# Decoder layer: the cross-attention's key projection moves into the self-attention, its values go through DRAM

## The chip, the core and the metric

The kernel runs on one core of one Trainium2 chip. Its time is the device time of one execution in microseconds (us). The engines are TensorE (PE; PEld is its weight load), VectorE (DVE), ScalarE (ACT), GpSimd (POOL) and SyncE (SP), which here only issues DMAs. Each runs its own instructions in order and waits on semaphores for the others.

## The reference, cut to what matters

`x` is 8 x 128 x 512 (1024 tokens of width 512 in 8 blocks of 128), `ctx` has the same shape. Post-norm decoder layer, all in float32:

```python
x = layernorm(x + self_attention(x, w_qkv, w_o))      # 32 heads of 16, 8 KV heads, RoPE, causal
K = (ctx @ Wk.T)                                        # 1024 tokens x 8 groups x 128
V = (ctx @ Wv.T)                                        # 1024 tokens x 8 groups x 128
Q = (x @ Wq.T)                                          # 32 heads of 128, 4 per group
x = layernorm(x + softmax(causal(Q K.T / sqrt(128))) V @ Wd.T)
h = silu(x @ W1.T) * (x @ W3.T)                         # 1792 wide, W = base + mean|w - base| * sign(w - base)
x = layernorm(x + h @ W2.T)
```

Attention is inside a block of 128 tokens, so there are 8 independent blocks.

## The kernel before

Products that need float32 precision are split: an operand is rounded to float32r (`_h`, on ACT or DVE), the remainder `_l` is a subtraction (on DVE or POOL), and `split_product` (L364 to L366) adds h*h, h*l and l*h in PSUM: three matmuls for one. PSUM is eight banks of 128 x 512.

**Stage 1, keys and values of the context.** SP loads `Wk` and `Wv` in eight pieces of 128 x 1024 (`wkv_r`) and the context in two halves (`cT_r`); ACT rounds, DVE subtracts. PE first computes the keys of the first half for all eight groups at once, k outermost, so that each arriving piece of the contraction is used by eight banks; then 8 value tiles, 8 key tiles of the second half and 8 value tiles, each 12 matmuls of 512 columns. Keys are copied by ACT (`key_out`) to `kT`, values by DVE (`value_out`) to `vv`; both stay in SBUF. That is 16 key tiles and 16 value tiles, 192 matmuls each. Between the last value tiles stand the first block's `project_qkv` and `turn_block`.

**Stage 2, self-attention.** `self_iteration(b, ...)` handles block b in eight slots g = 0 to 7 of four heads each. The slots are a software pipeline written out by hand, the same on every engine. In slot g, PE computes the scores of slot g+2 (`self_scores`, L488; float32, two passes of 512 columns), then transposes the normalised probabilities of slot g (`turn_probs`, L496). Between lie: DVE masks and takes the maximum of slot g+2 (`mask_and_max`, L1179, L1183), ACT the exponentials of slot g+1 (`exps`, L807), DVE the reciprocal (L1189), POOL the normalisation (`normalise`, L982). Each slot has an extra: `self_values` (L506) in slots 0 and 4, the output product `self_out` (L517, L519) in slots 1 and 5, and for block b+1 the projection `project_qkv` in slot 2, after which DVE applies RoPE (`rope`, L1144) and POOL adds (`rope_sums`, L1000). Then `turn_block(b+1, j)` (L479, L480) in slots 4, 5, 6 and 0 transposes queries and keys of four heads into bank j % 2, ACT copies the queries (`block_out`, L802) after its `turn_probs` copy (`self_turned`, L816), and DVE spreads the keys block-diagonally (`block_diagonal`, L1170). `turn_block(j)` waits for the copies of j-2, since the bank alternates. Blocks 1 to 6 run in a hardware loop; blocks 0 and 7 are written out. In block 0, ACT and DVE also prepare `wo` (`wo_round`, `wo_rest`), one of eight pieces in each slot. In block 7, the slots also hold the start of the cross-attention (`wq_round`, `xn_round`, `values_split`).

**Stage 3, cross-attention.** `cross_iteration(g)` for eight groups of eight blocks; a slot is one block. Every slot has the transposes, `cross_out` of the slot before (12 matmuls), `cross_values` (3), `cross_scores` and one `q_tile` (12) of the next group. DVE splits the values of the next group with two operations of 128 x 128 in every slot (`values_split`, L1221 and L1223). Slot 0 of a group also splits `wd` (`wd_round`, `wd_rest`, L1324).

**Stage 4, feed-forward**, is not touched except for the wait in front of its first load.

## Time and profile before

| | |
|---|---|
| median of 3 runs | 1072.56 us (1071.39 to 1073.95) |
| span of the profiled execution | 1074.7 us |
| PE busy | 1004.3 us (93%) |
| DVE, ACT, POOL busy | 719.3, 486.8, 328.9 us |
| chain that ended last | PE 77%, issue 7%, DVE 7%, POOL 4% |
| mean granted TensorE clock | 0.986 of full speed |

Busy time of PE counts the modelled end of each matmul, so a stretch of 25.2 us with 22.5 us busy holds more idle time than the difference. The start of one matmul to the start of the next is the better measure of a dense stretch. A figure such as 0.90 in the PEclk column is a mean of the two levels of the clock, 1.2 and 2.4 GHz.

### The profile page before, as it was taken

Reading aid. Unit: us, or ns where it says so; the run is one execution under the profiler, and the core shown is the slowest. Engines: PE = TensorE matmul, PEld = TensorE weight load, DVE = VectorE, ACT = ScalarE, POOL = GpSimd, SP = SyncE. Lnnn points to the kernel's source line nnn. Section 1 sums busy time; section 2 is a strip of 40 time slices with the busy share of each in tenths; the row PEclk is TensorE's granted clock in tenths of the full one; section 3 lists DMA queues with packets and bytes.
Section 4 is the critical chain, followed back from the end, with each engine's and each line's share of the span. In section 5 each row is a group of like instructions: output and inputs, shape, how many; then the busy total and the mean of one; then the engine's idle time right before and its main releaser. Section 6 shows DMA issues by size and latency. Waiting matters only on the chain.

```text
span 1074.7 us, 17760 instructions
## 1 busy us (share of the span) xinstructions
PE 1004.3 (93%) x4850; PEld 792.2 (74%) x4850; DVE 719.3 (67%) x2407; ACT 486.8 (45%) x1527; POOL 328.9 (31%) x292
## 2 busy tenths in 40 slices
PE   7999688888878999999999999999998899999995
PEld 5877445555546888888888888888876788888884
DVE  4205778888884757666675857676668767776645
ACT  4211877777764445453534444444454222212213
POOL 0000344444451424333242433334135402212002
PEclk9999889999999999999999999999999999999998
DMA  7012200000002323232322414141403322223002
GB/s 229 14 32 68 69 30 20 20 20 20 29 31 74 118 64 119 59 119 64 93 88 63 117 54 127 44 127 54 147 1 118 117 79 79 94 101 117 0 0 78
DMA packets 67732, 77.74 MB, mean 72 GB/s; under 512 B 4336, under 2 KB 47472, under 8 KB 67696
## 3 DMA queue, kind: packets, MB, share of 16 engines
q1 hardware_dynamic: 67696, 77.31, 22.7%
q8 instruction: 17, 0.28, 0.1%
q14 instruction: 19, 0.16, 0.0%
HBM read 75.19 MB, written 2.10 MB: 72 GB/s over the span
## 4 chain that ended last, share of the span: by engine, by line
PE 77%; issue 7%; DVE 7%; POOL 4%; ACT 2%; DMA 1%; DVEq 0%; POOLq 0%; SPq 0%; ACTq 0%
PE bank L364 22%; PE bank L366 21%; PE bank L365 21%; PE bank L588 5%; POOL prob L982 3%; PE bank L598 2%; PE bank L488 2%; PE bank L496 2%; DVE prob L1179 1%; POOL q_tok L1000 1%; DVE wd_l L1324 1%; DVE pT_l L1329 1%; PE bank L517 1%; ACT prob L807 1%; PE bank L519 1%
## 5 line engine op out<-in xcount | busy, mean ns | idle before, releaser
L982 POOL TENSOR_TENSOR prob<-prob,rinv 128x512 f32<-128x512 f32 x128 | 138.1, 1079 | 228.5 <-DVE rinv L1189 228.5
L807 ACT ACTIVATE prob<-prob,nbias 128x128 f32<-128x128 f32 x512 | 198.4, 394 | 21.0 <-DVE nbias L1183 20.9
L1179 DVE CUSTOM_DVE_ANT_0 prob<-bank,consts 128x128 f32<-128x128 f32 x512 | 117.7, 286 | 0.6 <-issue 0.6
L778 ACT ACTIVATE qc<-bank 128x512 f32<-128x512 f32 x64 | 38.3, 598 | 172.6 <-PE bank L366 172.5
L364 PE MATMUL bank<-xnT_h,wq_h 128*128 128x512 f32 x256 | 105.9, 414 | 2.1 <-ACT xnT_h L763 1.5
L364 PE MATMUL bank<-wd_h,aT_h 128*128 128x512 f32 x256 | 106.5, 416 | 0.9 <-DVE aT_l L1334 0.5
L366 PE MATMUL bank<-xnT_h,wq_l 128*128 128x512 f32 x256 | 100.6, 393 | 0.0
L366 PE MATMUL bank<-wd_h,aT_l 128*128 128x512 f32 x256 | 100.5, 393 | 0.0
L365 PE MATMUL bank<-xnT_l,wq_h 128*128 128x512 f32 x256 | 100.4, 392 | 0.0
L365 PE MATMUL bank<-wd_l,aT_h 128*128 128x512 f32 x256 | 100.0, 390 | 0.0
L807 ACT ACTIVATION_READ_ACCUMULATOR prob<-prob,nbias 128x1 f32 x512 | 98.6, 193 | 0.0
L364 PE MATMUL bank<-x2T_h,w_h 128*128 128x512 f32 x224 | 88.6, 396 | 3.8 <-issue 2.7
L1049 POOL TENSOR_TENSOR fd<-fw,fm 128x1024 f32<-128x1024 f32 x21 | 51.6, 2471 | 129.6 <-DVE wf L1356 129.6
L1329 DVE TENSOR_TENSOR pT_l<-bank,pT_h 128x512 fp32r<-128x512 f32 x64 | 44.1, 690 | 66.8 <-ACT pT_h L884 66.8
L366 PE MATMUL bank<-x2T_h,w_l 128*128 128x512 f32 x224 | 87.7, 392 | 0.0
L365 PE MATMUL bank<-x2T_l,w_h 128*128 128x512 f32 x224 | 87.7, 391 | 0.0
L1010 POOL TENSOR_TENSOR cw<-cw,cm 128x384 f32<-128x384 f32 x56 | 58.0, 1035 | 86.4 <-DMA cm<-fm_dram 86.4
L890 ACT ACTIVATE aT_h<-bank 128x512 fp32r<-128x512 f32 x64 | 38.2, 597 | 90.1 <-PE bank L366 90.1
L949 ACT ACTIVATE silu<-bank 128x512 f32<-128x512 f32 x28 | 16.8, 598 | 124.1 <-PE bank L366 124.1
L588 PEld LDWEIGHTS bank<-kT,qc 128*128 128x128 f32 x512 | 66.7, 191 | 4.9
L992 POOL TENSOR_TENSOR wq_l<-wq_r,wq_h 128x512 fp32r<-128x512 f32 x32 | 41.1, 1285 | 91.8 <-DVE wq_h L1213 91.8
L1334 DVE TENSOR_TENSOR aT_l<-bank,aT_h 128x512 fp32r<-128x512 f32 x64 | 44.3, 692 | 36.1 <-ACT aT_h L890 35.3
(140 smaller groups left out, 2363.7 us busy)
## 6 DMA issues: line engine op xcount, KB each, us to landing
cw<-fw_dram SPq DMA_DIRECT2D x56, 192.0 KB, 2.7
cm<-fm_dram SPq DMA_DIRECT2D x56, 192.0 KB, 2.9
fw<-fw_dram SPq DMA_DIRECT2D x21, 512.0 KB, 3.6
fm<-fm_dram SPq DMA_DIRECT2D x21, 512.0 KB, 4.5
wq_r<-wq_dram SPq DMA_DIRECT2D x32, 256.0 KB, 2.9
wd_r<-wd_dram SPq DMA_DIRECT2D x32, 256.0 KB, 3.4
wkv_r<-wkv_dram SPq DMA_DIRECT2D x8, 512.0 KB, 3.3
cT_r<-ctxT_dram SPq DMA_DIRECT2D x8, 256.0 KB, 5.5
```

The source lines that it names most:

```text
L364: pe.matmul(out, lh, rh, start=first, stop=False)
L365: pe.matmul(out, lh, rl, start=False, stop=False)
L366: return pe.matmul(out, ll, rh, start=False, stop=last)
L588: mm = pe.matmul(bank[1 + b % 2][:, bass.ts(e, P)], qc[:, e, bass.ts(b, P)], kT[:, g, bass.ts(b, P)], start=(e == 0), stop=(e == NE - 1), ...
L807: a = act.activation(prob[:, i, e, :], prob[:, i, e, :], ACT.Exp, bias=nbias[:, i, e:e + 1], scale=scale, accum_out=rsum[:, i, e:e + 1])
L982: pool.tensor_tensor(prob[:, i], prob[:, i], bcast(rinv[:, i, :], P, True), ALU.mult)\
L992: pool.tensor_tensor(wq_l[:, e, :, :].rearrange("p k d -> p (k d)"), wq_r[:, e % 2, :], wq_h[:, e, :, :].rearrange("p k d -> p (k d)").bit ...
L1010: pool.tensor_tensor(cw[:, :, :], cw[:, :, :], cm[:, :, :], ALU.subtract).then_inc(co_sub, 1)
L1049: pool.tensor_tensor(fd[:, m % 2, :], fw[:, m, :], fm[:, m, :], ALU.subtract).then_inc(fd_ready, 1)
L1179: m = dve.tensor_tensor_reduce(prob[:, i, e, :], score_bank[:, bass.ts(e, P)], cmask, 1.0, -3.4e38, ALU.add, ALU.max, rmax[:, i, e:e + 1])
L1329: dve.tensor_tensor(pT_l[:, :], bank[3 + b % 2][:, :], pT_h[:, :].bitcast(F32), ALU.subtract)\
L1334: dve.tensor_tensor(aT_l[:, b % 2, :], bank[5][:, :], aT_h[:, b % 2, :].bitcast(F32), ALU.subtract).then_inc(aT_l_ready, 1)
```

## The change

- Stage 1 holds only the value tiles: one pass over 8 tiles with k outermost, then 8 single tiles. The key tiles are gone from there.
- The values are no longer kept in SBUF. `value_out` copies a tile to one of four buffers `v_st`, `spill` writes it to a DRAM scratch `v_scratch` (512 bytes per partition and group), and `v_load` reads a group back as 128 x 1024 in two halves. `v_round` (ACT) and `v_rest` (DVE) split a group in four operations of 128 x 512, where `values_split` took sixteen of 128 x 128.
- The keys of group g are computed in `key_part(g, h, k)`, three matmuls each, eight parts per group, placed in slots 0 and 3 to 6 of the self-attention's iterations. Each group has its own load `wk_load`, rounding `wk_round` (ACT) and remainder `wk_rest` (POOL), and two copies `key_out`.
- The keys need banks 7 and 0. `turn_block` therefore uses columns 256 to 511 of bank 1 for all j, and waits for the copies of j-1. `project_qkv` is split into `project_kv` (slot 1, bank 1) and `project_q` (slot 2, bank 0). `self_out(b, 0)` moves from slot 5 to slot 7, with two buffers for `oT_h` and `oT_l`.
- All of `wo` is prepared before block 0, between the value copies. The residual comes in one load of `x` into `xs` instead of one load per block.
- The loop over blocks 1 to 6 is written out on PE, ACT, POOL, DVE and SP.
- The first feed-forward load waits for the last `q_tile` instead of the last value split.

The core of the diff:

```diff
+            def spill(t):
+                b, n = t // 2, t % 2
+                sp.wait_ge(v_copied, t + 1)
+                sp.dma_start(v_d[4 * n:4 * n + 4, :, b, :].rearrange("g p d -> p g d"),
+                             v_st[:, t % 4, :].rearrange("p (g d) -> p g d", g=4)).then_inc(v_out[t % 4], 16)
...
+            for t in range(2 * NB):
+                spill(t)
+                if t % 2 == 1 and t // 2 + 2 < 2 * NE:
+                    wo_load(t // 2 + 2)
...
+            sp.dma_start(xs[:, :, :], x_d.rearrange("b p m -> p b m")).then_inc(res_in, 16)
+            wk_load(1)
+            for b in range(2, NB):
                 x_load(b)
-                res_load(b - 1)
...
+                wk_load(b)
...
+            def v_load(g, h):
+
+                if counted(2 * (g - 1) + h + 1):
+                    sp.wait_ge(vg_ready, 2 * (g - 1) + h + 1)
+                rows = slice(4 * h, 4 * h + 4)
+                sp.dma_start(v_r[:, rows, :], v_d[g][:, rows, :]).then_inc(v_in[h], 16)
+
...
+            def key_part(g, h, k):
+
+                if k == 0:
+                    pe.wait_ge(wk_h_ready, g + 1)
+                    pe.wait_ge(wk_l_ready, g + 1)
+                    if h == 1:
+                        pe.wait_ge(rope_ready, g + 1)
+                    elif g == 0:
+                        pe.wait_ge(v_copied, 16)
+                    elif g == 1:
+                        pe.wait_ge(k_copied, 1)
+                    else:
+                        pe.wait_ge(y_done, g - 1)
+                mm = split_product(bank[0 if h else 7][:, :], wk_h[:, k, :], wk_l[:, k, :],
+                                   cT_h[h][:, k, :], cT_l[h][:, k, :], k == 0, k == KT - 1)
+                if k == KT - 1:
+                    mm.then_inc(k_done, 1)
 
...
-                pe.transpose(bank[j % 2][:, 0:P], q_tok[:, bass.ts(j, P)], ident)
-                pe.transpose(bank[j % 2][:, P:2 * P], k_rep[:, bass.ts(j, P)], ident).then_inc(blkT_ready, 1)
+                if 4 * b + j > 0:
+                    pe.wait_ge(qT_ready, 4 * b + j)
+                    pe.wait_ge(bd_ready, 4 * b + j)
+                pe.transpose(bank[1][:, 2 * P:3 * P], q_tok[:, bass.ts(j, P)], ident)
+                pe.transpose(bank[1][:, 3 * P:4 * P], k_rep[:, bass.ts(j, P)], ident).then_inc(blkT_ready, 1)
...
                         self_scores(b + 1, g - 6)
-                    if g == 0 and not first:
-                        self_values(b - 1, 1)
+                    if g == 0:
+                        if first:
+                            key_part(0, 1, 1)
+                        else:
+                            self_values(b - 1, 1)
+                            key_part(b, 1, 3)
+                            turn_block(b, 3)
+                    if g == 1:
+                        if first:
+                            key_part(0, 1, 2)
+                            key_part(0, 1, 3)
+                        else:
+                            self_out(b - 1, 1)
+                        if not last:
+                            project_kv(b + 1)
+                    if g == 2 and not last:
+                        project_q(b + 1, 0, 2)
+                    if g == 3 and not (first or last):
+                        key_part(b + 1, 0, 0)
+                        key_part(b + 1, 0, 1)
                     if g == 4:
                         self_values(b, 0)
...
+                    if 4 <= g <= 6 and not last:
+                        turn_block(b + 1, g - 4)
+                    if first:
+                        for h, k in {4: ((0, 0), (0, 1)), 5: ((0, 2), (0, 3)), 6: ((1, 0), (1, 1)),
+                                     7: ((1, 2),)}.get(g, ()):
+                            key_part(1, h, k)
+                    elif not last:
+                        for h, k in {4: ((0, 2),), 5: ((0, 3), (1, 0)), 6: ((1, 1), (1, 2))}.get(g, ()):
+                            key_part(b + 1, h, k)
+                    if g == 7:
+                        self_out(b, 0)
                     turn_probs(s, g)
-                    if g == 5:
-                        self_out(b, 0)
-                    if not last:
-                        if g == 2:
-                            project_qkv(b + 1, 2, 8)
-                    if g == 0 and not first:
-                        turn_block(b, 3)
...
-            project_qkv(0, 0, 8)
-            value_tile(1, 5)
-            value_tile(1, 6)
+            project_kv(0)
+            project_q(0, 0, KT)
+            value_tile(13)
+            value_tile(14)
             pe.wait_ge(consts_in, 16)
             turn_block(0, 0)
+            value_tile(15)
             turn_block(0, 1)
-            value_tile(1, 7)
             self_scores(0, 0)
             self_scores(0, 1)
+            key_part(0, 0, 0)
+            key_part(0, 0, 1)
             turn_block(0, 2)
+            key_part(0, 0, 2)
+            key_part(0, 0, 3)
             turn_block(0, 3)
...
+            key_part(0, 1, 0)
+            for b in range(NB):
...
+            def wk_round(g):
+                act.wait_ge(wk_in, 16 * (g + 1))
+                if g > 0:
+                    act.wait_ge(k_done, 2 * g)
+                act.activation(wk_h[:, :, :], wk_r[:, :, :], ACT.Copy).then_inc(wk_h_ready, 1)
...
                     self_turned(b, g)
-                    if g == 0 and not last:
-                        x_round(b + 1)
-                    if not last:
-                        if g == 4:
-                            block_out(b + 1, 0)
-                        if g == 5:
-                            block_out(b + 1, 1)
-                        if g == 6:
-                            block_out(b + 1, 2)
-                    if g == 0 and not first:
-                        block_out(b, 3)
-                    if first:
-                        wo_round(g)
+                    if g == 0:
+                        if first:
+                            key_out(0, 0)
+                        else:
+                            block_out(b, 3)
+                            key_out(b, 1)
+                    if g == 1:
+                        if first:
+                            key_out(0, 1)
+                        if not last:
+                            wk_round(b + 1)
+                    if 4 <= g <= 6 and not last:
+                        block_out(b + 1, g - 4)
+                    if g == 5 and b + 2 < NB:
+                        x_round(b + 2)
+                    if g == 6 and not last:
+                        key_out(b + 1, 0)
...
+            for c in range(2 * NE):
+                wo_round(c)
...
+            x_round(1)
+            for i in range(4):
+                act.wait_ge(v_out[i], 64)
+            for b in range(NB):
+                self_iteration(b)
...
+                    if b == 1 and not first:
+                        v_round(g, 1)
+                    if b == 4 and not last:
+                        v_round(g + 1, 0)
...
+            def value_out(t):
+                dve.wait_ge(v_ready, t + 1)
+                if t >= 4:
+                    dve.wait_ge(v_out[t % 4], 16 * (t // 4))
+                dve.tensor_copy(v_st[:, t % 4, :], bank[t % 8][:, :]).then_inc(v_copied, 1)
...
-                dve.tensor_tensor(bd[:, j, :, :], bcast(bank[j % 2][:, P:2 * P], 8, False),
+                dve.tensor_tensor(bd[:, j, :, :], bcast(bank[1][:, 3 * P:4 * P], 8, False),
...
-            def values_split(g, b, first):
-                s = 8 * g + b
-                if not first:
-                    dve.wait_ge(cross_pv, s - 7)
-                src = vv[:, b, bass.ts(g, P)]
-                dve.tensor_copy(vg_h[:, b, :], src).then_inc(vg_h_ready, 1)
-                dve.wait_ge(vg_h_ready, s + 1)
-                dve.tensor_tensor(vg_l[:, b, :], src, vg_h[:, b, :].bitcast(F32), ALU.subtract)\
-                   .then_inc(vg_ready, 1)
...
-            value_out(1, 4)
+            for c in range(6):
+                value_out(2 * c)
+                value_out(2 * c + 1)
+                wo_rest(c)
+            value_out(12)
...
+            value_out(13)
+            wo_rest(6)
+            value_out(14)
             block_diagonal(0, 0)
+            value_out(15)
             block_diagonal(0, 1)
-            value_out(1, 7)
...
+                    if b == 2 and not first:
+                        v_rest(g, 1)
                     if not last:
                         if b < NE:
                             wq_round(g + 1, b, False)
-                        values_split(g + 1, b, False)
+                        if b == 5:
+                            v_rest(g + 1, 0)
```

What the table of slots gives on PE, in slots 5 and 6 of an iteration of the loop. The order of before, from the scores of slot 7 on (the names are as above; `bd` and `qT` are the spread keys and copied queries, an L496 row is `turn_probs`):

```order
555 L488 MATMUL bank<-bd,qT 128x512 [waits masked]
556 L479 MATMUL bank<-consts,q_tok 128x128 [waits qT_ready,bd_ready,k_rep_ready,qk_ready]
557 L480 MATMUL bank<-consts,k_rep 128x128
558 L496 MATMUL bank<-consts,prob 128x128 [waits pT_copied,norm_done]
559 L496 MATMUL bank<-consts,prob 128x128 x3
560 L512 REGISTER_ALU
561 L517 MATMUL bank<-wo_s,oT_h 128x512 [waits y_done,wo_ready,oT_l_ready]
```

The same place in the changed kernel:

```order
702 L521 MATMUL bank<-bd,qT 128x512 [waits masked,bd_ready,qT_ready]
703 L512 MATMUL bank<-consts,q_tok 128x128 [waits qT_ready,bd_ready,k_rep_ready,qk_ready]
704 L513 MATMUL bank<-consts,k_rep 128x128
705 L392 MATMUL bank<-cT_h,wk_h 128x512
706 L393 MATMUL bank<-cT_l,wk_h 128x512
707 L394 MATMUL bank<-cT_h,wk_l 128x512
708 L392 MATMUL bank<-cT_h,wk_h 128x512 [waits rope_ready,wk_l_ready,wk_h_ready]
709 L393 MATMUL bank<-cT_l,wk_h 128x512
710 L394 MATMUL bank<-cT_h,wk_l 128x512
711 L529 MATMUL bank<-consts,prob 128x128 [waits pT_copied,norm_done]
712 L529 MATMUL bank<-consts,prob 128x128 x3
713 L521 MATMUL bank<-bd,qT 128x512 [waits masked,bd_ready,qT_ready]
```

Six key matmuls stand between the block's transposes and those of the probabilities, where nothing stood, and the output product that followed is gone from this slot.

On DVE, from slot 0 to slot 1 of a group in the cross-attention, before (`wd_l` of L1324 is the last of four, `pT_l` of L1329 belongs to slot 1):

```order
621 L1324 TENSOR_TENSOR wd_l<-wd_r,wd_h 128x512 [waits wd_h_ready]
622 L1210 ISA
623 L1212 REGISTER_ALU [waits wq_in0]
624 L1213 CAST wq_h<-wq_r 128x512 [waits q_ready]
625 L1219 ISA
626 L1221 ISA [waits cross_pv]
627 L1221 COPY vg_h<-vv 128x128
628 L1222 REGISTER_ALU
629 L1223 TENSOR_TENSOR vg_l<-vv,vg_h 128x128 [waits vg_h_ready]
630 L1328 REGISTER_ALU
631 L1329 TENSOR_TENSOR pT_l<-bank,pT_h 128x512 [waits pT_h_ready]
```

And in the changed kernel:

```order
1110 L1395 TENSOR_TENSOR wd_l<-wd_r,wd_h 128x512 [waits wd_h_ready]
1111 L1294 ISA
1112 L1296 REGISTER_ALU [waits wq_in0]
1113 L1297 CAST wq_h<-wq_r 128x512 [waits q_ready]
1114 L1399 REGISTER_ALU
1115 L1400 TENSOR_TENSOR pT_l<-bank,pT_h 128x512 [waits pT_h_ready]
```

The value split between the cast of `wq_h` and `pT_l` is gone.

## Rows read from the trace of the kernel before

**Rows 1.** Busy time by stretch: us, each engine, PEclk, DMA share, GB/s.

```profile
0.00:106.52 106.52, 97.43 (x420) 79.31 (x421) 35.42 (x59) 28.11 (x40) 3.27 (x6) 1.00 0.26 83
106.52:139.22 32.70, 22.11 (x96) 13.83 (x95) 24.68 (x111) 28.41 (x100) 11.23 (x10) 0.90 0.24 74
139.22:168.01 28.79, 25.21 (x114) 14.85 (x113) 23.25 (x119) 20.65 (x81) 12.52 (x11) 0.88 0.06 20
168.01:294.14 126.13, 112.47 (x561) 68.64 (x561) 104.84 (x549) 97.39 (x395) 60.48 (x55) 1.00 0.07 23
294.14:348.24 54.10, 44.38 (x223) 30.97 (x222) 34.10 (x149) 31.13 (x104) 16.82 (x16) 0.97 0.17 52
348.24:408.40 60.16, 60.16 (x315) 50.98 (x314) 38.67 (x151) 25.67 (x88) 22.44 (x21) 1.00 0.29 88
408.40:774.00 365.60, 361.92 (x1875) 304.42 (x1874) 247.19 (x911) 166.53 (x552) 128.38 (x120) 1.00 0.29 87
```

**Rows 2.** Timeline of PE, the matmul after the first pass: start, us, instruction.

```profile
32.14 0.39 PE L364 MATMUL bank<-wv_h,cT_h 128*128 128x512 f32 x1
```

**Rows 3.** The tile `wqkv_r`: its four loads, from issue to landing.

```profile
DMA to landing us min/median/max: 3.2/3.7/4.9
```

**Rows 4.** Chain of waits in time, within one iteration: start, us, what.

```profile
219.67 0.99 PE bank L506 x8
...
221.25 0.11 PE bank L479
...
221.47 0.86 PE bank L488 x2
222.33 0.36 PE bank L517
...
222.93 0.23 PE bank L517
...
224.32 0.44 PE bank L496 x4
...
228.82 0.12 PE bank L364
```

**Rows 5.** Timeline of all engines, from the projection's end to slot 4.

```profile
205.04 0.69 DVE L1144 TENSOR_TENSOR rope<-bank,consts 128x512 f32<-128x512 f32 x1 [1.30 <-PE bank L366]
...
209.28 0.30 PE L479 MATMUL bank<-consts,q_tok 128*128 128x128 f32 x1 [1.13 <-POOL q_tok L1000]
...
210.13 0.66 PE L496 MATMUL bank<-consts,prob 128*128 128x128 f32 x4 [0.44 <-POOL prob L982]
...
210.82 0.60 ACT L816 ACTIVATE pT<-bank 128x512 f32<-128x512 f32 x1
...
211.32 0.27 ACT L802 ACTIVATE qT<-bank 128x128 f32<-128x128 f32 x1
...
211.62 1.23 DVE L1170 TENSOR_TENSOR bd<-bank,consts 128x1024 f32<-128x1024 f32 x1 [0.21 <-ACT qT L802]
```

**Rows 6.** Timeline of all engines in block 7: two waits, on DVE and PE.

```profile
308.51 0.43 DVE L1213 CAST wq_h<-wq_r 128x512 fp32r<-128x512 f32 x1 [1.71 <-DMA wq_r<-wq_dram]
...
317.17 1.00 PE L496 MATMUL bank<-consts,prob 128*128 128x128 f32 x4 [2.37 <-POOL prob L982]
```

**Rows 7.** Timeline of all engines at a group boundary, slots 0 and 1.

```profile
413.25 0.42 DVE L1213 CAST wq_h<-wq_r 128x512 fp32r<-128x512 f32 x1
...
413.75 1.29 POOL L992 TENSOR_TENSOR wq_l<-wq_r,wq_h 128x512 fp32r<-128x512 f32 x1 [5.14 <-DVE wq_h L1213]
...
413.85 1.35 DVE L1223 TENSOR_TENSOR vg_l<-vv,vg_h 128x128 fp32r<-128x128 f32 x1
...
415.12 0.68 DVE L1329 TENSOR_TENSOR pT_l<-bank,pT_h 128x512 fp32r<-128x512 f32 x1
```

**Rows 8.** Line L1223: count, durations in ns min/median/max.

```profile
L1223 DVE TENSOR_TENSOR vg_l<-vv,vg_h x64: 291/293/1351, 313.6 to 769.1; 128x128 fp32r<-128x128 f32 x64
```

**Rows 9.** Timeline of PE in block 0: the gap ahead of slow matmuls.

```profile
126.96 0.45 PE L479 MATMUL bank<-consts,q_tok 128*128 128x128 f32 x1 [2.92 <-issue]
```

More of the change, by code:

```diff
@@ L219, in decoder_layer @@
         wd_h_ready, wd_l_ready, wd_used = sem("wd_h_ready"), sem("wd_l_ready"), sem("wd_used")
+        v_in = [sem(f"v_in{i}") for i in range(2)]
         vg_h_ready, vg_ready = sem("vg_h_ready"), sem("vg_ready")
@@ L543, in self_iteration @@
-                    if g == 1 and not first:
-                        self_out(b - 1, 1)
-                    turn_probs(s, g)
-                    if g == 5:
-                        self_out(b, 0)
-                    if not last:
-                        if g == 2:
-                            project_qkv(b + 1, 2, 8)
-                    if g == 0 and not first:
-                        turn_block(b, 3)
+                    if 4 <= g <= 6 and not last:
+                        turn_block(b + 1, g - 4)
@@ L553, in self_iteration @@
+                    turn_probs(s, g)
+                    if g == 2 and not last:
+                        project_q(b + 1, 2, KT)
                     if last and 2 <= g <= 5:
@@ L862, in _ @@
             block_out(0, 3)
-            self_iteration(0, True, False)
-            with act.Fori(1, NB - 1) as b:
-                self_iteration(b, False, False)
-            self_iteration(NB - 1, False, True)
+            x_round(1)
+            for i in range(4):
+                act.wait_ge(v_out[i], 64)
+            for b in range(NB):
+                self_iteration(b)
             q_out(0, 1, True, 1)
@@ L1010, in co_subtract, with wk_rest, self_iteration @@
                 pool.tensor_tensor(cw[:, :, :], cw[:, :, :], cm[:, :, :], ALU.subtract).then_inc(co_sub, 1)
-            def self_iteration(b, first, last):
+            def wk_rest(g):
+                pool.wait_ge(wk_h_ready, g + 1)
+                pool.tensor_tensor(wk_l[:, :, :], wk_r[:, :, :], wk_h[:, :, :].bitcast(F32), ALU.subtract)\
+                    .then_inc(wk_l_ready, 1)
+            def self_iteration(b):
+                first, last = b == 0, b == NB - 1
                 for g in range(8):
@@ L1015, in self_iteration @@
                         normalise(slot_of(b, g) + 1, (g + 1) % 4)
+                    if g == 1 and not last:
+                        wk_rest(b + 1)
                     if g == 2 and not first:
@@ L1019, in self_iteration @@
                         wq_rest(0, g - 1)
-                    if g == 0 and not last:
-                        x_rest(b + 1)
                     if g == 2 and not last:
                         rope_sums(b + 1)
+                    if g == 5 and b + 2 < NB:
+                        x_rest(b + 2)
             pool.wait_ge(consts_in, 16)
             x_rest(0)
+            wk_rest(0)
             rope_sums(0)
             normalise(0, 0)
-            self_iteration(0, True, False)
-            with pool.Fori(1, NB - 1) as b:
-                self_iteration(b, False, False)
-            self_iteration(NB - 1, False, True)
+            x_rest(1)
+            for b in range(NB):
+                self_iteration(b)
             def w13_rest(c):
@@ L1312, in _ @@
             values_twice(0)
-            self_iteration(0, True, False)
-            with dve.Fori(1, NB - 1) as b:
-                self_iteration(b, False, False)
-            self_iteration(NB - 1, False, True)
+            wo_rest(7)
+            for b in range(NB):
+                self_iteration(b)
             heads_rest(NB - 1, 1)
```

388 lines of the change are left out of this document (181 added, 207 removed).

## The prediction

> **What bounds the kernel now.** I read the busy time by stretch first, since the change touches stages with different limits. [rows 1] Its stretches are cut at the first score matmul of block 0 (106.52), of block 1 (139.22), of block 2 (168.01), of block 7 (294.14), at the steady cross-attention (348.24) and at two group boundaries. PE is busy nearly all the time in stage 1 (0 to 106.52) and in the cross-attention (348 to 774), and has room only in the self-attention. There the loop's blocks take 126.13 / 5 = 25.2 us each, block 0 takes 32.7 and block 1 28.8, the last two at a mean clock of 0.90 and 0.88. So the question is what 192 key matmuls cost inside those iterations, where they cost their full price in stage 1.
>
> Then the chain of waits within one iteration gives PE's prices, start to start. [rows 4] Scores of a slot 0.86, transposes of probabilities 0.44, `self_values` 0.99, a 512-column matmul 0.23, a 256-column one 0.12, a 128-column transpose 0.11, and the first split or output matmul after a float32 one 0.36 instead of 0.23. One iteration before holds 8 x 0.86 + 8 x 0.44 + 2 x 0.99 + 8 x 0.11 + 16 x 0.23 + 12 x 0.23 + 12 x 0.12 = 21.2 us, and about 0.4 for switches. Of 25.2 us some 3.6 are idle. A block's share of keys is 24 x 0.23 = 5.5 us. It doesn't fit: the gaps can take two thirds of it, and the rest lengthens the iteration.
>
> **Stage 1.** The first pass is the same 96 matmuls, with `wv` for `wk`, and ends at 32.14. [rows 2] Next is value tile 8, which waits for the first value copy, and DVE now does that only after the four `wqkv` remainders. Their loads are issued at once instead of after the value tiles. They queue on SP behind the second half of the context, which waits for the remainders of the first, so I estimate the first two to be split by about 25. The third and fourth then land 3.7 later [rows 3] and need about 0.9 each on ACT and DVE (768 columns, where 512 take 0.60 and 0.68 [rows 5, 7]), so the first copy is ready near 31, before PE needs it. With the longest landing, 4.9, it is ready near 33, and PE waits 1. I take 0. After that: five tiles, 60 x 0.23 = 13.7; projection of block 0, 12 x 0.23 + 12 x 0.12 = 4.2; three tiles 8.2; four `turn_block`, 0.9; two scores, 1.7; five key parts, 15 x 0.23 = 3.5. The sum from 32.1 is 64.3. The waits for `bd` before the third and fourth `turn_block` I put at 1, between 0 and 3. Block 0 starts at 65.3 instead of 106.5: **-41.2**.
>
> What hides there: the spills. A tile takes PE 2.7 us and there are four `v_st` buffers, so a spill may take up to some 8 us before it delays a copy; the landings shown take 3.2 to 4.9 [rows 3]. The eight `wo` pieces need two ACT operations and one DVE operation of 512 columns each, 1.2 and 0.7 us beside tiles of 2.7. The 2 MB load of `x` has `wk_load(1)` queued behind it on SP; the first needs it in slot 1 of block 0, some 10 us after it is issued. I take nothing for these, and 3 us if that cover is thin.
>
> **Block 0.** PE's work is scores 6.9, transposes 3.5, `self_values` 1.0, three `turn_block` 0.7, one `self_out` 1.9, projection 4.2, ten key parts 6.9, switches 1: 26.1. Add the waits of the next paragraph, 2.8, and 1.1 for RoPE's chain before slot 4, which has no key part ahead of it in block 0. So 30 us, where it took 32.7 with the `wo` work on ACT. **-2.7**.
>
> **Blocks 1 to 6.** PE's work is 21.2 + 5.5 and nine switches of 0.13, 27.8 us. The change also adds a wait. `turn_block(j)` waits for the copies of j-1, and ACT's `block_out` comes after the copy of this slot's transposed probabilities. In slot 4 the transposes start at 210.13, and `bd` is done at 211.62 + 1.23 = 212.85. PE is past the transposes and the next scores after 0.44 + 0.86, at 211.43. [rows 5] Before, the next `turn_block` needed only j-2 and went ahead. Now PE waits 1.4 us, and nothing can pass it: the key parts of that slot stand behind it in PE's queue, and the transposes too. [rows 5] The same holds from slot 5 to 6, since there the key parts are again ahead of the transposes. From slot 6 to 0 there is enough work between. That is 2.8 us an iteration. RoPE's chain, 4.3 us from the projection's end (RoPE starts at 205.04) to slot 4's `turn_block` at 209.28 [rows 5], is covered by scores, two key parts, transposes, scores and values, 4.5 us. DVE needs 104.84 / 5 = 21.0 us and ACT 19.5 per iteration [rows 1], ACT 1.7 more for three copies, so neither is the bound; POOL gets 1.3 more for `wk_rest`. The iteration is 27.8 + 2.8 = 30.6, instead of 25.2: 5 x 5.4 = +27 for blocks 2 to 6, and +1.8 for block 1, which loses its slow clock. **+28.8**. The bounds: 27.8 if the wait is hidden, and 25.2 + 5.5 + 2.8 = 33.5 if no key matmul fills an old gap.
>
> A value remainder of 0.29 us took 1.35 while POOL's `wq_l` ran. [rows 7, 8] The new `wk_rest`, 1.3 us on POOL like `wq_l`, could do the same to one DVE operation per iteration: at most 1.06, or 7 us in all. I add none, since DVE reads PSUM in most of slots 1 and 2. By the Trainium skill, "SBUF — State Buffer", section "SBUF: two separate sides", DVE and GpSimd share a port pair as an exclusive lock, which also binds a DVE operation with two SBUF inputs against a GpSimd one that reads SBUF; by that rule, the trace agrees, and the sum would be up to 7 us more if the two met every time.
>
> **Block 7 to the cross-attention.** DVE's wait of 1.71 for `wq_r` goes, as its load no longer waits behind the residual's, and the value splits of slots 4 and 5 go, some 2 us. But PE's gap of 2.37 before slot 6's transposes [rows 6] also loses `self_out(7, 0)` as filler, and one key part is added. I take **-2**, between -5 and +2.
>
> **Cross-attention.** The first group takes 60.16 us, the next six 365.6 / 6 = 60.9. [rows 1] At the boundary `pT_l` starts at 415.12, behind the value split that waited for POOL until then; without it, `pT_l` starts after the cast, near 413.7. [rows 7] That is 1.4 earlier, more than the 0.8 that the boundary costs. Seven boundaries: **-5.6**, between -6 and 0. The two new operations of 0.7 on DVE and on ACT are in slots 1, 2, 4 and 5, where both have room. What is late next is PE itself, which has no gap in a slot. The later feed-forward load is hidden by two slots of 7.5 us, and costs a landing if it isn't; I take 0.
>
> **The sum.** -41.2 - 2.7 + 28.8 - 2 - 5.6 = -22.7. The profiled span of 1074.7 becomes 1052. It lies 2.1 above the median of the runs, 1072.56, so the median becomes **1050**.
>
> **Rivals.** *A, the wait is hidden*: DVE and ACT are quicker in straight code and the `bd` chain ends as PE arrives. That is 7 x 2.8 less, 1030. For it speaks that register instructions of the loop vanish; against it, that 1.23 of the 2.7 us are one DVE operation.
>
> *B, the keys fill nothing*: the old gaps sit where `turn_block` and the normalisation are waited for, not where the key parts stand, and each iteration takes 33.5. That is 7 x 2.9 more, 1070, or about 1062 if half of it. For it: three of eight slots get no part. Against it: slots 3 to 5, where the long waits were, do.
>
> *C, slower than before: the clock falls.* PE's matmuls took 0.45 instead of 0.30 right after a gap of 2.92 in block 0 [rows 9], and the mean clock was 0.90 and 0.88 in blocks 0 and 1 [rows 1], the lower of the levels 1.2 and 2.4 GHz for part of the time. If the new waits let it fall, PE's 7 x 27.8 = 195 us go at half speed for a share of them; from a share of 12% the gain of 22.7 is gone, and at a quarter the time is 1050 + 49 = 1099. Against it: the clock stood at 1.00 through blocks 2 to 6 with gaps of 3.6 us an iteration, and the new waits are 1.4 each. By the Trainium skill, "TensorE: Matmul & The Clock Gate", section "What's actually happening", the throttled level is the default and activity releases it. By that rule, the trace agrees so far, and denser work is on the safe side.
>
> **How the numbers follow.** The forecast, 1042 to 1057, 0.47; A, 1028 to 1041, 0.2; B, 1058 to 1069, 0.2; within 0.2% of before, which is about what a measurement of this kernel can tell from no change, 0.03; C, 0.1. The range of 8 in 10 reaches from 1032 to 1066. Faster 0.87, same 0.03, slower 0.1.
>
> **What would show it.** Block 0's first scores near 65; six blocks of 30.6 us; on PE two waits of 1.4 for `bd` ahead of the transposes of `q_tok` in slots 5 and 6; a clock of 1.00 in them; group boundaries like the other slots. Wrong it would be if the value copies hold up PE before 65, if the iteration is under 29 or over 32, or if the clock column falls there.

## The result: 1.1% to 1.4% faster, half to two thirds of the gain forecast

The first comparison gave 1062.24 us (1057.39 to 1063.13, five executions) against 1073.95 (1071.39 to 1074.31), a ratio of 0.9893 with an interval of 0.9872 to 0.9915. Two later ones of the same two kernels gave 0.9859 (0.9833 to 0.9885) and 0.9885 (0.9865 to 0.9905). The forecast was 22.7 us less; the medians show 11.7, 15.0 and 12.7 less. The profiled executions, with spans of 1074.7 and 1055.6, show 19.1. Both differences need an answer: 3.6 us between the sum and the two traces, and 4 to 7 between the traces and the medians.

**The profile after.** First the busy time by stretch, cut at the same events as [rows 1]; blocks 1 to 6 are the third and fourth row. Columns as there.

```profile
0.00:66.62 66.62, 56.97 (x244) 45.90 (x245) 37.87 (x73) 28.49 (x48) 5.74 (x8) 1.00 0.70 214
66.62:96.75 30.13, 26.09 (x126) 17.33 (x125) 20.04 (x103) 20.43 (x81) 13.39 (x13) 1.00 0.18 67
96.75:127.93 31.18, 27.69 (x139) 18.02 (x138) 21.21 (x110) 20.78 (x82) 13.39 (x13) 1.00 0.06 18
127.93:283.86 155.93, 138.47 (x682) 90.09 (x681) 106.10 (x550) 103.34 (x409) 65.18 (x60) 1.00 0.05 16
283.86:335.70 51.84, 43.19 (x226) 30.39 (x225) 29.51 (x127) 32.20 (x107) 16.62 (x16) 1.00 0.18 59
335.70:395.74 60.04, 60.04 (x314) 50.82 (x313) 31.52 (x136) 26.19 (x89) 22.13 (x21) 1.00 0.32 97
395.74:755.89 360.15, 360.15 (x1873) 304.87 (x1872) 206.36 (x827) 172.75 (x564) 127.28 (x120) 1.00 0.32 94
755.89:1055.60 299.71, 279.49 (x1260) 228.21 (x1258) 212.19 (x369) 89.46 (x168) 74.04 (x55) 0.99 0.23 81
```

The clock is 1.00 in blocks 0 and 1, where it was 0.90 and 0.88. Each group of the cross-attention takes 60.03, with PE busy all the time, where the first took 60.16 and the next six 60.93 each. Against [rows 1] this gives the account of the span:

| stretch | before | after | difference | forecast |
|---|---|---|---|---|
| to block 0's first scores | 106.5 | 66.6 | -39.9 | -41.2 |
| block 0 | 32.7 | 30.1 | -2.6 | -2.7 |
| blocks 1 to 6 | 154.9 | 187.1 | +32.2 | +28.8 |
| block 7 to the cross-attention | 54.1 | 51.8 | -2.3 | -2 |
| seven groups | 425.8 | 420.2 | -5.6 | -5.6 |
| the rest | 300.7 | 299.7 | -1.0 | 0 |
| span | 1074.7 | 1055.6 | -19.1 | -22.7 |

Next, one iteration: the timeline of the kernel after from slot 4 of one block to slot 7. Columns: start, duration, engine, line, operation, and in brackets the idle time before it with what ended it. It answers to [rows 5].

```profile
239.93 0.60 ACT L874 ACTIVATE pT<-bank 128x512 f32<-128x512 f32 x1 [0.18 <-PE bank L529]
240.42 0.27 ACT L860 ACTIVATE qT<-bank 128x128 f32<-128x128 f32 x1
240.72 1.23 DVE L1254 TENSOR_TENSOR bd<-bank,consts 128x1024 f32<-128x1024 f32 x1 [0.25 <-ACT qT L860]
242.10 0.30 PE L512 MATMUL bank<-consts,q_tok 128*128 128x128 f32 x1 [1.35 <-DVE bd L1254]
...
246.54 0.30 PE L512 MATMUL bank<-consts,q_tok 128*128 128x128 f32 x1 [1.34 <-DVE bd L1254]
...
248.81 0.60 ACT L874 ACTIVATE pT<-bank 128x512 f32<-128x512 f32 x1 [1.62 <-PE bank L529]
249.30 0.27 ACT L860 ACTIVATE qT<-bank 128x128 f32<-128x128 f32 x1
249.46 0.60 ACT L803 ACTIVATE kT<-bank 128x512 f32<-128x512 f32 x1
...
250.31 0.47 PE L552 MATMUL bank<-wo_s,oT_h 128*128 128x512 f32 x1 [0.68 <-ACT kT L803]
```

The two waits for `bd` are where the prediction put them and as long (1.35 and 1.34, forecast 1.4). The last line is one it didn't have. `self_out(b, 0)` in slot 7 writes bank 7, which holds the first half of the new keys until ACT has copied it (L803). That copy stands last in ACT's slot 6, and PE waits 0.68 for it. The waits of PE in blocks 2 to 6 (total, number, longest) are these two kinds and no other, so nothing on PE's path waits for the new `wk_rest`, for which the prediction had allowed up to 7 us:

```profile
PE bank L512 <- DVE bd L1254: 13.4, 10, 1.3
PE bank L552 <- ACT kT L803: 3.4, 5, 0.7
```

The same view of the kernel before, over five iterations, has short waits of another kind: the probabilities and the transposed queries came late.

```profile
PE bank L496 <- POOL prob L982: 7.6, 13, 1.0
PE bank L479 <- POOL q_tok L1000: 5.6, 5, 1.1
```

In stage 1, PE waits for the first value copy, which the prediction had put at 0, since two landings of the `wqkv` pieces took 5.61 and 4.66 us and not 3.7. They are pieces of the chain that ended last (start, duration, what):

```profile
17.30 5.61 DMA wqkv_r<-wqkv_dram
...
25.75 4.66 DMA wqkv_r<-wqkv_dram
```

In PE's timeline the wait for the copy and a later one for `bd` read:

```profile
33.02 0.47 PE L392 MATMUL bank<-wv_h,cT_h 128*128 128x512 f32 x1 [0.95 <-DVE v_st L1196]
...
65.67 0.30 PE L512 MATMUL bank<-consts,q_tok 128*128 128x128 f32 x1 [1.24 <-DVE bd L1254]
```

### The profile page after: what moved, and what is told of

Read it like the earlier page. It is cut to its first block, busy times and chain, and to the rows that moved or that the text cites. A ratio compares the mean times of both kernels' runs of the same rounds, so it can differ in the third digit from the quotient of the medians.

```text
span 1055.6 us, 17197 instructions
## 1 busy us (share of the span) xinstructions
PE 992.1 (94%) x4850; PEld 785.6 (74%) x4850; DVE 664.8 (63%) x2291; ACT 493.6 (47%) x1547; POOL 337.8 (32%) x300
## 4 chain that ended last, share of the span: by engine, by line
PE 84%; DVE 6%; issue 4%; ACT 2%; DMA 2%; POOL 1%; SPq 0%; ACTq 0%; POOLq 0%; DVEq 0%
PE bank L392 22%; PE bank L394 22%; PE bank L393 22%; PE bank L640 5%; PE bank L521 3%; PE bank L529 2%; PE bank L650 2%; DVE bd L1254 2%; PE bank L552 1%; PE bank L539 1%; PE bank L554 1%; DMA wqkv_r<-wqkv_dram 1%; PE bank L512 1%; ACT qT L860 1%; DMA wv_r<-wv_dram 1%
## 5 line engine op out<-in xcount | busy, mean ns | idle before, releaser
L874 ACT ACTIVATE pT<-bank 128x512 f32<-128x512 f32 x64 | 38.2, 596 | 72.8 <-PE bank L529 72.5
L1065 POOL TENSOR_TENSOR wq_l<-wq_r,wq_h 128x512 fp32r<-128x512 f32 x32 | 41.2, 1286 | 92.4 <-DVE wq_h L1297 92.4
```

What stands on the lines that cost most here:

```text
L1065: pool.tensor_tensor(wq_l[:, e, :, :].rearrange("p k d -> p (k d)"), wq_r[:, e % 2, :], wq_h[:, e, :, :].rearrange("p k d -> p (k d)").bit ...
```

## The experiments

Iterations are measured between the same event in blocks 2 and 7, where no low clock disturbs them.

### The changed kernel again, twice: where the medians come from

> The changed kernel once more, with a new profile. The profiled execution of the first comparison had a span of 1055.6 us at a mean clock of 0.996; the four others took 4 to 6 us longer at 0.991 to 0.994. Theory 1, the clock: the difference is one stretch at 1.2 GHz, some 5 us long, and a profile with a clock of 0.991 to 0.994 shows it in one place with the rest of the span unchanged (iterations 31.2, groups 60.0). Theory 2, the work: longer landings or waits spread over the span, and every stage is some 0.5% longer at the same clock column. Ratio to the kernel before 0.989 by both.

> The changed kernel a third time. Theory 1: its true ratio lies where both intervals so far meet, 0.987 to 0.9885, and the two medians, 1062.2 and 1057.4, differ by which executions had one more stretch at 1.2 GHz (mean clock 0.991 to 0.994 instead of 0.996). The executions then fall in two groups, near 1057 at 0.996 and near 1062 at 0.992. Theory 2: the first comparison was the exception, all executions are near 1057 at 0.996 and the ratio is 0.986.

Run "again": 1057.37 (1056.77 to 1059.75), profile with a span of 1055.5 and a clock of 0.996. Run "again2": 1060.13 (1057.58 to 1063.81). Fourteen executions in three comparisons (one more, of 1061.9, is left out, since its recorded clock of 0.944 doesn't fit its span) have spans of 1055.0 to 1057.9 at 0.994 to 0.997, eight of them, and of 1058.8 to 1061.3 at 0.991 to 0.994, six of them. So the clock goes with the time, as theory 1 said, though not in two clean groups. Its "one place" was not seen: all three profiles of this kernel fell at 0.996, and none in the slower group. What they do show is that such a stretch moves. The profile of again2 has 0.83 in block 7, where the first had 1.00, and its block 7 is 1.7 us longer.

```profile
300.00:310.00 10.00, 7.09 (x30) 5.67 (x30) 4.79 (x19) 5.51 (x21) 4.48 (x4) 0.83 0.22 71
```

The first profile has its low stretch early in the feed-forward instead, where again2 has 1.00:

```profile
790.00:800.00 10.00, 7.74 (x37) 6.16 (x38) 7.53 (x25) 3.94 (x13) 5.46 (x5) 0.90 0.49 159
800.00:810.00 10.00, 9.46 (x49) 7.92 (x48) 8.47 (x20) 5.62 (x12) 7.05 (x6) 0.93 0.13 52
```

The profile of "kT_early" below, at 0.992, has both: 0.85 in block 7 (300 to 310), and 0.83 twice in the feed-forward (790 to 800 and 820 to 830). That the slower executions of the changed kernel carry more such stretches is therefore likely, but no profile of it shows it.

What a low clock costs a kernel in which PE is the bound is about span x (1 - clock). The profiled execution before, 1074.7 at 0.986, carries 15.0 us of it. The 35 later executions of that kernel had spans of 1067.9 to 1074.0 with a median of 1071.0 at 0.989: 11.8. After, 1055.6 at 0.996 carries 4.2, and 1061.3 at 0.991 carries 9.6. Without that share the kernel before takes 1057 to 1062 in all of them, and the changed one 1050 to 1054. By this account some 8 us of the profiled 19.1 are work and waits, and 11 are clock. It is an estimate: the spans of the changed kernel do rise by about 1 us for each 0.001 of clock, but those of the kernel before by only 0.6, and PE is not the bound in its slow blocks 0 and 1 (22.1 of 32.7 us busy in block 0), so 11 is an upper figure. What fell away for certain is the stretch in blocks 0 and 1 of [rows 1]; what else differs varies from execution to execution.

### Key parts ahead of `turn_block`, and the early key copy

```diff
-                    if 4 <= g <= 6 and not last:
-                        turn_block(b + 1, g - 4)
+                    if g == 4 and not last:
+                        turn_block(b + 1, 0)
...
+                    if 5 <= g <= 6 and not last:
+                        turn_block(b + 1, g - 4)
```

> In slots 5 and 6 the key parts stand ahead of turn_block, nothing else is changed. Theory 1: PE's two waits for bd of 1.35 an iteration (242.10 and 246.54) are pure loss, and two key parts of 0.69 each cover the one, two the other; six iterations of 31.2 become 28.5 and block 0 loses some 2, so the time falls by about 18 us, ratio to the kernel before 0.972. Theory 2, the wait only moves: PE next waits for the normalised probabilities or for the kT copy, the iteration stays at 30 or more, and the gain is under 7 us, ratio 0.983 or more.

Measured: 1042.28 us, ratio 0.9709 (0.9686 to 0.9733), iterations 142.10 / 5 = 28.4. Theory 1 in the iteration. Twelve matmuls an iteration changed places with the transposes behind which they stood, and 2.8 us went, as much as the two waits had taken (13.4 / 5 = 2.7). The time is 15.1 below the changed kernel's in the same comparison, not 18, and its four executions have clocks of 0.990 to 0.992 where that one has 0.994 to 0.997. Nothing else became late. First the five iterations in the view by stretch, then PE's only wait in them:

```profile
123.35:265.45 142.10, 138.08 (x682) 90.55 (x681) 106.06 (x550) 103.43 (x410) 65.14 (x59) 1.00 0.06 18
```

and, in the view of waits, with total, number and longest:

```profile
PE bank L552 <- ACT kT L805: 3.4, 5, 0.7
```

The second edit moves ACT's copy of the first half of the keys:

```diff
-                    if g == 6 and not last:
+                    if g == 5 and not last:
                         key_out(b + 1, 0)
```

> ACT copies the first half of the keys at the end of slot 5 instead of the end of slot 6, nothing else is changed. Theory 1: self_out(b, 0) in slot 7 waits 0.68 for that copy in every iteration, and without it the six iterations take 30.5 instead of 31.2 and the time falls by 4 to 5 us, ratio to the kernel before 0.985. Theory 2: the copy at its new place delays x_round and the exponentials of slot 6 by 0.6, PE waits for the probabilities instead, and the time stays, ratio 0.989.

Measured: 1055.70 us, 0.9839 (0.9815 to 0.9864), iterations 151.35 / 5 = 30.3, 0.9 less than 31.2. The copy now stands ahead of `x_round`. PE's wait for it is gone, the two for `bd` stand as they did (13.5, 10, 1.3). At 0.9 an iteration, six iterations are about 5.4 shorter by the trace, but the time is only 1.7 below that of the changed kernel in the same comparison (4 to 5 were expected), and the intervals overlap. The clock is 0.990 to 0.992 here and was 0.994 to 0.997 there, which by the estimate above is worth some 5 us, enough for what is missing.

> Both edits together. Theory 1: PE has no wait left in an iteration, which takes 27.8 us, the sum of its instructions; seven blocks at 3.4 less give 23 us, ratio to the kernel before 0.968, and the keys then fill all that was idle. Theory 2: with both waits gone the pipeline of masks, exponentials and normalisation is late, as it was in the kernel before (3.6 us idle of 25.2), the iteration is 29 or more, ratio 0.975 or more.

Measured: 1035.13 us, 0.9646 (0.9623 to 0.9669). Theory 1: PE has no wait in the five iterations, and they take 27.5, where the sum of PE's instructions had been put at 27.8. The two edits add: 2.8 + 0.9 = 3.7 = 31.2 - 27.5. The time is 22.2 us below the changed kernel's in the same comparison, where 23 were expected.

```profile
122.32:259.88 137.56, 136.91 (x681) 90.99 (x680) 106.76 (x550) 102.98 (x410) 65.39 (x60) 1.00 0.06 18
```

### What the keys cost, and what the arrangement costs

```diff
-                mm = split_product(bank[0 if h else 7][:, :], wk_h[:, k, :], wk_l[:, k, :],
-                                   cT_h[h][:, k, :], cT_l[h][:, k, :], k == 0, k == KT - 1)
                 if k == KT - 1:
+                    mm = pe.matmul(bank[0 if h else 7][:, :], wk_h[:, k, :], cT_h[h][:, k, :], start=True, stop=True)
```

> The changed kernel with turn_block ahead of the key parts as it was, and 22 of an iteration's 24 key matmuls left out, so the keys are incomplete. With the other order and the early key copy the iteration went from 27.5 to 27.0 without them. Theory 1: the arrangement alone (turn_block after the copies of j-1) makes an iteration of 27.0, so in the changed kernel the keys cost 31.2 - 27.0 = 4.2 of their 5.5 us, since they stand behind the wait instead of in it. Theory 2: every key matmul costs its 0.23, and the iteration is 26.1.

Measured: 56.33 / 2 = 28.2 in the two iterations whose clock stayed at 1.00. Neither size: the 5.1 us of matmuls taken out bring 3.0. Theory 1 had left out that the wait for the key copy stays here. It had cost 0.9 an iteration in "kT_early", and with that 27.0 becomes 27.9. The waits in the two iterations are those for `bd` and for the key copy, and beside them those for `q_tok` and the probabilities, which the keys had covered:

```profile
PE bank L511 <- DVE bd L1253: 5.4, 4, 1.3
PE bank L511 <- POOL q_tok L1072: 3.0, 2, 1.5
PE bank L551 <- ACT kT L802: 1.4, 2, 0.7
PE bank L528 <- POOL prob L1054: 0.9, 2, 0.4
```

> Key parts ahead of turn_block and the early key copy, and of each half's twelve key matmuls only one is left (the last), so the keys are incomplete: 22 matmuls of 0.23 us fewer in each iteration. Theory 1, PE's work is the bound with them: the iteration goes from 27.5 to 22.5, and keys cost their full price. Theory 2, the pipeline has its own length, 25.2 us as in the loop before: the iteration goes from 27.5 to about 25, so of the 5.5 us of keys 3 lie in time that was idle.

Measured: 80.96 / 3 = 27.0 instead of 27.5. Neither theory's number. Without the keys in front of it, PE waits again, for `bd`, and at up to 1.5 for the transposed queries:

```profile
PE bank L511 <- DVE bd L1255: 7.4, 6, 1.3
PE bank L511 <- POOL q_tok L1074: 4.5, 3, 1.5
PE bank L528 <- POOL prob L1056: 1.3, 3, 0.4
```

So the same 22 matmuls, 5.1 us of work, cost 3.0 in the order in which half of them stand behind the wait, and 0.5 in the order in which these stand ahead of it. The kernels without the keys were each run once.

```diff
-                if counted(4 * b + j - 1):
-                    pe.wait_ge(qT_ready, 4 * b + j - 1)
...
-                pe.transpose(bank[j % 2][:, 0:P], q_tok[:, bass.ts(j, P)], ident)
+                if counted(4 * b + j):
+                    pe.wait_ge(qT_ready, 4 * b + j)
...
+                pe.transpose(bank[1][:, 0:P], q_tok[:, bass.ts(j, P)], ident)
```

The copies on ACT and DVE read bank 1 accordingly.

> The kernel before, in which turn_block puts all j into bank 1 and waits for the copies of j-1 instead of j-2; nothing else, and no keys in the iterations. Theory 1: the new wait of 1.35 comes twice an iteration there too, but in part in place of the waits of up to 1.0 for the probabilities, so iterations go from 25.3 to about 27. Theory 2, the prediction's own sum: it adds in full, 25.3 + 2.7 = 28. Theory 3: it hides in the 3.6 us that were idle, and iterations stay at 25.3.

Measured: 131.50 / 5 = 26.3, against 25.2 before (one execution). Between theories 1 and 3. There is one wait for `bd` an iteration, not two, beside the old ones: in the kernel before, `self_out` stood in slot 5 and covered the other. The change moved it to slot 7.

```profile
PE bank L479 <- DVE bd L1170: 6.7, 5, 1.3
```

Two places for the transposes within bank 1 were not tried: PE would write the bank while ACT and DVE read it, and nothing orders them.

### The loop written out

```diff
-            with pe.Fori(1, NB - 1) as b:
+            for b in range(1, NB - 1):
```

The same on the other engines.

> The kernel before with its loop over blocks 1 to 6 written out on all five engines, nothing else. Theory 1: the hardware loop cost nothing on the path, iterations stay at 25.2 and the ratio to the kernel before is 1.000 (within 0.002). Theory 2: branches and register arithmetic of the loop are part of the 3.6 idle us, and iterations take 24.5 or less, ratio 0.995 or less. By both, its clock column shows whether the slow stretch from 120 to 150 us comes in each execution.

Measured: 1070.85 us (ten executions), 0.9984 (0.9972 to 0.9997), iterations 125.47 / 5 = 25.1 instead of 25.2. So the loop cost next to nothing, 0.1 an iteration, and writing it out explains little of the change. The low clock in the first blocks is there too, from 110 to 150:

```profile
110.00:120.00 10.00, 9.31 (x41) 6.69 (x42) 4.85 (x36) 8.91 (x27) 4.36 (x4) 0.83 0.25 79
120.00:130.00 10.00, 6.80 (x31) 3.50 (x30) 8.58 (x35) 8.14 (x29) 3.77 (x3) 0.85 0.17 54
130.00:140.00 10.00, 6.83 (x25) 4.05 (x24) 8.73 (x39) 8.68 (x31) 3.25 (x3) 0.84 0.17 53
```

### The values of the cross-attention in pieces again

```diff
-                    if b == 2 and not first:
-                        v_rest(g, 1)
+                    if b < 4 and not first:
+                        v_piece(g, b + 4)
+                    if b >= 4 and not last:
+                        v_piece(g + 1, b - 4)
                     if not last:
                         if b < NE:
                             wq_round(g + 1, b, False)
-                        if b == 5:
-                            v_rest(g + 1, 0)
```

`v_piece` is a cast and a remainder of 128 x 128 on DVE. ACT's `v_round` in slots 1 and 4 goes with it.

> The changed kernel with one part undone in the cross-attention: DVE again splits the values of a group in sixteen operations of 128 x 128, a cast and a remainder in each slot, and ScalarE's part in it is gone. Values still go through DRAM. Theory 1: the split in small pieces is what made a group 60.93 instead of 60.02 us, because the pair at the group boundary (and the remainder that meets POOL there) makes the transposed probabilities late; groups take 60.9 again, and the time rises by 5.4 to 6 us, ratio to the kernel before 0.992. Theory 2: the boundary's cost was the place of wq_round and the pair behind it, or the values in SBUF, and the groups stay at 60.0, ratio 0.987.

Measured: 1059.14 us, 0.9873 (0.9855 to 0.9891), six groups in 360.35, 60.06 each. Theory 1 fell: the sixteen operations cost nothing in this place. But here they stand ahead of `wq_round`, and in the kernel before they stood behind it [rows 7]. So the next run put them behind.

> As in the run with the values split in pieces, but the pair of 128 x 128 stands behind wq_round on DVE in slots 0 to 3, as it did in the kernel before, not ahead of it. Theory 1, the place and not the number of pieces: the remainder vg_l then runs beside POOL's wq_l and takes about 1.35 us instead of the 0.29 it took ahead of it, the transposed probabilities of the boundary slot come 1 us later, and groups take 60.9 again. Theory 2: what the boundary cost before had to do with the values in SBUF or with the loads, and groups stay at 60.0.

Measured (one execution): six groups in 369.20, 61.5 each, more than the 60.9 expected. In these six groups PE waits six times for `pT_l`, as it did in the kernel before. The view of waits first for the kernel before, then for this run:

```profile
PE bank L364 <- DVE pT_l L1329: 3.7, 6, 0.6
```

```profile
PE bank L393 <- DVE pT_l L1408: 4.9, 6, 0.8
```

Below are the durations of `vg_l` on DVE, minimum, median and maximum in ns, with the pieces ahead of `wq_round`:

```profile
L1209 DVE TENSOR_TENSOR vg_l<-v_r,vg_h x56: 291/293/295, 369.4 to 782.8; 128x128 fp32r<-128x128 f32 x56
```

And with the pieces behind it, where the two operations of one slot from the timeline stand first:

```profile
407.73 1.28 POOL L1065 TENSOR_TENSOR wq_l<-wq_r,wq_h 128x512 fp32r<-128x512 f32 x1 [2.77 <-DVE wq_h L1305]
407.82 1.34 DVE L1209 TENSOR_TENSOR vg_l<-v_r,vg_h 128x128 fp32r<-128x128 f32 x1
```

```profile
L1209 DVE TENSOR_TENSOR vg_l<-v_r,vg_h x56: 291/293/1351, 368.9 to 790.8; 128x128 fp32r<-128x128 f32 x56
```

With the order of two operations on DVE as the only edit, the remainder takes 0.29 or 1.34, and the group 60.0 or 61.5. In the long form it comes four times in each of the six groups, as in the kernel before. There the first group had its four too and still took 60.16, so the wait is paid only at a boundary. The change's gain at the boundaries is therefore not that of larger pieces: small ones in a place away from POOL's remainder have it as well. By the Trainium skill, "SBUF — State Buffer", section "SBUF: two separate sides", DVE and GpSimd hold a shared port pair one at a time; this pair of runs agrees, since DVE's operation starts 0.09 us after POOL's and ends 0.15 after it (409.16 and 409.01). Why it costs 1.5 a group here and cost 0.9 in the kernel before stays open; the waits shown differ by only 0.2 a group.

### A version that beats both

On top of the first two edits, DVE makes two value copies before the third remainder of `wqkv`, and `self_out(7, 0)` moves one slot up:

```diff
+                if k == 2:
+                    value_out(0)
+                    value_out(1)
                 dve.wait_ge(wqkv_h_ready, k + 1)
...
-                    if g == 7:
+                    if g == (6 if last else 7):
                         self_out(b, 0)
```

> Key parts ahead of turn_block and the early key copy, and two more edits: DVE makes the first two value copies ahead of the third and fourth remainder of wqkv, and in block 7 self_out(7, 0) stands in slot 6 instead of 7. Theory 1: PE's wait of 1.4 at 33 us goes, and 1.8 of its wait of 2.3 before the transposes of slot 6 in block 7, together 3 us below the version with the first two edits; ratio to the kernel before 0.962. Theory 2: the remainders of wqkv are then late for the projection of block 0, and slot 7 waits in block 7 instead, so the ratio stays at 0.9646.

Measured: 1031.08 us (1028.40 to 1031.52, five executions), ratio 0.9611 (0.9594 to 0.9628), the fastest of all. Expected were 3 us below the version with two edits; it is 4.1. That version was timed in another comparison, at clocks of mostly 0.991 where this one has 0.994 to 0.996, and the intervals of the two ratios overlap, so the size of the step is not settled by the times. The trace shows both parts: PE no longer waits for the first value copy (1.4 in "fill_kT"), and its wait ahead of slot 6's transposes in block 7 fell from 2.3 to 0.4:

```profile
277.04 0.66 PE L529 MATMUL bank<-consts,prob 128*128 128x128 f32 x4 [0.41 <-POOL prob L1057]
```

## Why the prediction was right and wrong

The direction and the range (1032 to 1066) held; the central 1050 was 12 us too low, and the time fell in the stretch that had been given to rival B. Step by step:

- **Stage 1**, -41.2, measured -39.9. "I take 0" for the first value copy was wrong by 0.95, though the text had named this case ("With the longest landing, 4.9, it is ready near 33, and PE waits 1"). The waits for `bd`, put at 1, took 1.24.
- **Block 0**, 30 us, measured 30.1, with its waits of 2.7 for `bd` and 1.0 for RoPE.
- **Blocks 1 to 6** is the term of the sum that failed: 30.6 us forecast, 31.2 measured. Both waits for `bd` came as worked out. PE's own work was put at 27.8 and is 27.5, as "fill_kT" shows, which hid a third of the miss. The missed part is the wait of `self_out(b, 0)` for the key copy: 0.68 in the trace, and 0.9 when "kT_early" took it away. The diff has it in a line, `pe.wait_ge(k_copied, min(2 * b + 3, 2 * NG))`. The prediction moved `self_out` to slot 7 without asking what it then waits for. Together with block 1 that is 3.4 of the 3.6 us between sum and trace. It had also listed `self_out` as work of the iteration, but not as the cover that it had been in slot 5 (run "one_place").
- **The step from the profile to the median** failed by more: "It lies 2.1 above the median of the runs, 1072.56, so the median becomes 1050." In all executions with both numbers the time is some 1.8 above the span, so this one stood 3.9 above its median; that alone changes nothing, as the difference was carried over whole. But a difference between two single profiles holds their clocks too. The one before was among the longest executions of its kernel, and the one after among the shorter ones of its kernel. The prediction took its sum from one profile with 15.0 us of low clock and had no term for the 3 to 10 us that the changed kernel still carries, nor for its change from execution to execution. This step is shown by the times and clocks, and its size only by the estimate above.
- **Block 7**, **the group boundaries** and **the feed-forward load** came within 1 us each. For block 7 that is partly luck. Its stretch before stood at a clock of 0.97, which may be up to 1.6 of the 2.3 us (0.03 x 54.1), and in again2, at 0.83 for 10 us, the gain is 0.6. Of the mechanism, DVE's wait for `wq_r` fell from 1.71 to 0.43, but PE's wait ahead of slot 6's transposes stayed, 2.37 before and 2.29 after. The boundaries had the right size for the right reason, POOL's remainder beside DVE's. But the split in larger pieces was not needed for it, as the order alone does it. The seven boundaries at 0.8 were in fact 0.1 for the first group and 0.9 for each of the next six.
- **Rival A** didn't come, since the `bd` chain is no quicker in straight code (1.23 for the operation, as before). **Rival B** gave the band in which the time fell, but not the reason: the iteration took 31.2, not 33.5, and of 5.1 us of key matmuls 3.0 were paid. B's reason was that they stand where no old gap is. The cause was that half of them stand behind the new wait in PE's queue: with those put ahead of it, they cost 0.5. **Rival C** didn't come: the clock didn't fall in blocks 1 to 6 and rose in blocks 0 and 1.

What the prediction saw and didn't use: it wrote that "the key parts of that slot stand behind it in PE's queue". A wait with movable work directly behind it is an edit waiting to be made, and it was worth 15 us, as much as the change itself in that comparison.

## What to carry to other kernels

Filler work helps only if it stands in front of the wait, in the queue of the engine that waits; here it cost 0.5 of 5.1 us in front, and 3.0 with half of it behind. When an operation moves to another slot, ask again what it waits for there and what it used to cover where it was. Before a difference between two single profiles is taken for a forecast of medians, work out span x (1 - clock) for both and compare the rest; where the engine has gaps it is an upper figure.

## What was not expected of the hardware

The low clock of blocks 0 and 1 is not an accident of one execution. It is in the profile before, in "unrolled" (0.83, 0.85, 0.84) and in "one_place", three of three profiles in which PE has no key matmuls there. In the nine profiles with all key matmuls the clock column shows 1.00 through blocks 0 to 6. With 22 of 24 of them taken out it fell again in both runs, to 0.66 in "no_keys" and to 0.86 (70 to 80) and 0.85 (220 to 230) in "no_keys_fill_kT":

```profile
110.00:120.00 10.00, 7.74 (x23) 3.82 (x23) 7.05 (x33) 7.47 (x30) 4.97 (x5) 0.66 0.08 27
```

So a part of the keys' gain is that they keep PE at work in the first blocks. An estimate for its size is up to 6.7 us by the shares of [rows 1] (0.10 x 32.7 + 0.12 x 28.8).
